# First stage of a two-layer transformer kernel: who reverses x, who squares the half-angle sine, and in what order TensorE turns and multiplies

## The edit

ScalarE makes the eight reversed copies in place of GpSimd, four before it copies the turned tiles of x and four after. ScalarE also squares the half-angle sine and turns it into cosine, which takes one small and two 128 x 768 operations off VectorE's chain; VectorE now waits for ScalarE's cosine at the point where it waited for the sines. TensorE turns the first four reversed tiles ahead of the tiles of x, and both kinds go through four banks in place of two; only four reversed tiles are left between taps(0) and taps(1). VectorE masks a whole reversed tile in one instruction in place of four, and masks the first four ahead of adding the skip term D to the taps. The first Hankel rows come in two reads of four positions each, which puts five reads in place of four, and the first loads of the key cache wait for the third read in place of the second.

```diff
--- before.py
+++ after.py
@@ -171,7 +171,7 @@
         sin_arg, sin_ok = sem("sin_arg"), sem("sin_ok")
         taps_in, taps_ps, taps_cp, taps_sb, pad_out, taps_out = (sem(n) for n in (
             "taps_in", "taps_ps", "taps_cp", "taps_sb", "pad_out", "taps_out"))
-        hank_in = [sem(f"hank_in{i}") for i in range(4)]
+        hank_in = [sem(f"hank_in{i}") for i in range(5)]
         xrev_ok = sem("xrev_ok")
         xf_done, xt_done, xf_cp, xr_cp = sem("xf_done"), sem("xt_done"), sem("xf_cp"), sem("xr_cp")
         conv_done, conv_cp = sem("conv_done"), sem("conv_cp")
@@ -261,6 +261,14 @@
         A_Z1, A_RH, A_SM = 0, 44 * KB, 48 * KB
         A_ZT = 36 * KB
 
+        HANKEL = ((0, 4), (4, 4), (8, 8), (16, 8), (24, 8))
+
+        def reversed_bank(t):
+            return (2, 3, 4, 7)[t % 4]
+
+        def turned_x_bank(t):
+            return (0, 1, 5, 6)[t % 4]
+
         def token_weights(m):
             return wide(A_ if m >= 8 else M_, (A_Z1 if m >= 8 else M_U) + (m % 8) * 512)
 
@@ -340,7 +348,7 @@
                 for e in range(8):
                     sp.dma_start(v(M_, (M_FB + i) * SLOT + e * R0, [512, 4], [1, R0]),
                                  dap(ffnB, (8 * i + e) * HID * R0, [[R0, P], [P * R0, 4], [1, R0]])).then_inc(slot_in[i], 16)
-            sp.wait_ge(hank_in[1], 16)
+            sp.wait_ge(hank_in[2], 16)
 
 
             def key_load(i, half):
@@ -547,12 +555,6 @@
                 pts(maskr[:, j * B:(j + 1) * B], lenf[:, :], cst[:, C_FR + j:C_FR + j + 1], ALU.is_gt, 1.0, ALU.mult).then_inc(mask_ok, 1)
 
 
-            pool.wait_ge(x_in, 16)
-            for t in range(NT):
-                nc.gpsimd.tensor_copy(v(M_, M_Y + t * HID, [P, NJ], [1, P]),
-                                      v(A_, A_X + t * HID + P - 1, [P, NJ], [-1, P])).then_inc(xrev_ok, 1)
-
-
             zeros = idxv[0:S, 0:P - 1].bitcast(F32)
             nc.gpsimd.memset(zeros, 0.0).then_inc(zero_ok, 1)
             pool.wait_ge(zero_ok, 1)
@@ -564,13 +566,14 @@
                 pool.wait_ge(taps_out, 16 * half + 16)
                 if half == 0:
                     pool.wait_ge(pad_out, 16)
-                for g in (0, 1) if half == 0 else (2, 3):
-                    if g == 1:
+                for g in (0, 1, 2) if half == 0 else (3, 4):
+                    first, n = HANKEL[g]
+                    if g == 2:
                         pool.wait_ge(taps_ps, 2)
-                    if g == 2:
+                    if g == 3:
                         pool.wait_ge(xt_done, NT)
-                    pool.dma_start(v(A_, g * 8 * 512, [512, 8], [1, 512]),
-                                   dap(kpad, g * 8 * KPAD, [[1, P], [KPAD, 8], [1, 512]])).then_inc(hank_in[g], 16)
+                    pool.dma_start(v(A_, first * 512, [512, n], [1, 512]),
+                                   dap(kpad, first * KPAD, [[1, P], [KPAD, n], [1, 512]])).then_inc(hank_in[g], 16)
 
 
             pool.wait_ge(conv_done, 8)
@@ -682,20 +685,18 @@
 
 
             def turn_x(t):
-                q = t % 2
-                if t >= 2:
-                    pe.wait_ge(xf_cp, t - 1)
+                if t >= 4:
+                    pe.wait_ge(xf_cp, t - 3)
                 for j in range(NJ):
-                    last = tp(bank(q, P, j * P), v(A_, A_X + t * HID + j * P, [1, P]))
+                    last = tp(bank(turned_x_bank(t), P, j * P), v(A_, A_X + t * HID + j * P, [1, P]))
                 last.then_inc(xf_done, 1)
 
             def turn_reversed(t):
-                q = t % 2
                 pe.wait_ge(xrev_ok, t + 1)
-                if t >= 2:
-                    pe.wait_ge(xr_cp, t - 1)
+                if t >= 4:
+                    pe.wait_ge(xr_cp, t - 3)
                 for j in range(NJ):
-                    last = tp(bank(2 + q, P, j * P), v(M_, M_Y + t * HID + j * P, [1, P]))
+                    last = tp(bank(reversed_bank(t), P, j * P), v(M_, M_Y + t * HID + j * P, [1, P]))
                 last.then_inc(xt_done, 1)
 
             def taps(g):
@@ -709,18 +710,19 @@
             pe.wait_ge(tp_act, 4)
             pe.wait_ge(tp_dve, 4)
             pe.wait_ge(x_in, 16)
+            pe.wait_ge(exp_arg, 1)
+            for t in range(NT // 2):
+                turn_reversed(t)
             for t in range(NT):
                 turn_x(t)
             pe.wait_ge(taps_in, 1)
+            pe.wait_ge(xf_cp, NT)
             taps(0)
-            for t in range(NT // 2):
+            for t in range(NT // 2, NT):
                 turn_reversed(t)
             taps(1)
-            for t in range(NT // 2, NT):
-                turn_reversed(t)
-
-
-            pe.wait_ge(xf_cp, NT)
+
+
             pe.wait_ge(xr_cp, NT)
             for n, landed in ((2, 192), (3, 144)):
                 slot_jobs(M_FB + n % 2, n, landed)
@@ -739,8 +741,9 @@
                 g, q = h // 4, h % 4
                 if q == 0 and g >= 4:
                     pe.wait_ge(conv_cp, g - 3)
-                if h % 8 == 0:
-                    pe.wait_ge(hank_in[h // 8], 16)
+                for i in range(5):
+                    if h == HANKEL[i][0]:
+                        pe.wait_ge(hank_in[i], 16)
                 for d in range(NJ):
                     last = mm(bank(4 + g % 4, (NJ - d) * B, q * P + d * B),
                               v(A_, h * 512 + d * P, [1, P]),
@@ -1180,12 +1183,25 @@
             act.wait_ge(sin_arg, 1)
             nc.scalar.activation(v(A_, A_BIG + 768, [1, 768]), v(A_, A_BIG + 3 * 768, [1, 768]), ACT.Sin).then_inc(sin_ok, 1)
             nc.scalar.activation(v(A_, A_BIG + 2 * 768, [1, 768]), v(A_, A_BIG + 3 * 768, [1, 768]), ACT.Sin, scale=0.5).then_inc(sin_ok, 1)
+            act.wait_ge(sin_ok, 2)
+            nc.scalar.activation(v(A_, A_BIG, [1, 768]), v(A_, A_BIG + 2 * 768, [1, 768]), ACT.Square).then_inc(sin_ok, 1)
+            act.wait_ge(sin_ok, 3)
+            nc.scalar.activation(v(A_, A_BIG + 2 * 768, [1, 768]), v(A_, A_BIG, [1, 768]), ACT.Copy, bias=1.0, scale=-2.0).then_inc(sin_ok, 1)
             all_jobs(1, lambda j: (wide(M_, M_BW + j * 512), bank(j)))
 
 
+            def reverse_rows(t):
+                copy(v(M_, M_Y + t * HID, [P, NJ], [1, P]),
+                     v(A_, A_X + t * HID + P - 1, [P, NJ], [-1, P])).then_inc(xrev_ok, 1)
+
+            act.wait_ge(x_in, 16)
+            for t in range(NT // 2):
+                reverse_rows(t)
             for t in range(NT):
                 act.wait_ge(xf_done, t + 1)
-                copy(v(x1T, t * P, [TOK, NJ], [1, P]), v(PS, (t % 2) * 512, [P, NJ], [1, P])).then_inc(xf_cp, 1)
+                copy(v(x1T, t * P, [TOK, NJ], [1, P]), v(PS, turned_x_bank(t) * 512, [P, NJ], [1, P])).then_inc(xf_cp, 1)
+            for t in range(NT // 2, NT):
+                reverse_rows(t)
             for half in range(2):
                 act.wait_ge(taps_ps, half + 1)
                 copy(v(A_, A_KQ + half * 512, [1, 512], rows=KQ), v(PS, (5 + half) * 512, [1, 512], rows=KQ)).then_inc(taps_cp, 1)
@@ -1593,11 +1609,10 @@
             link(tt(tmp(17), tmp(16), hi16(16), ALU.add))
             link(ve.reciprocal(tmp(17), tmp(17)))
 
-            dve.wait_ge(sin_ok, 2)
+            dve.wait_ge(sin_ok, 4)
             s1 = v(A_, A_BIG + 768 + 1, [NX, 16])
-            h1 = v(A_, A_BIG + 2 * 768 + 1, [NX, 16])
-            link(tt(tmp(10), h1, h1, ALU.mult))
-            link(tt(tmp(10), tmp(10), tmp(9), ALU.mult))
+            h1 = v(A_, A_BIG + 1, [NX, 16])
+            link(tt(tmp(10), h1, tmp(9), ALU.mult))
             link(stt(tmp(10), tmp(10), -2.0, tmp(8), ALU.mult, ALU.add))
             link(tt(tmp(11), s1, tmp(9), ALU.mult))
 
@@ -1611,8 +1626,6 @@
             link(stt(v(A_, A_T + 32 * 20, [16, 2], [1, 16]), v(A_, A_T + 32 * 20, [16, 2], [1, 16]), 2.0, v(A_, A_T + 32 * 17, [0, 2], [1, 16]),
                      ALU.mult, ALU.mult))
 
-            link(tt(big(2), big(2), big(2), ALU.mult))
-            link(ts(big(2), big(2), -2.0, ALU.mult, 1.0, ALU.add))
             dve.wait_ge(exp_ok, 1)
             link(tt(big(5), big(2), big(4), ALU.mult))
             link(stt(big(6), big(1), -1.0, big(4), ALU.mult, ALU.mult))
@@ -1637,16 +1650,22 @@
 
             dve.wait_ge(d_in, 16)
             dve.wait_ge(mask_ok, 2 * NJ)
-            for half in range(2):
+            def mask_reversed(t):
+                dve.wait_ge(xt_done, t + 1)
+                tt(v(M_, M_U + t * BT4, [TOK, NJ], [1, BT4], [B, S]), v(PS, reversed_bank(t) * 512, [P, NJ], [S, BT4], [1, S]),
+                   mk(NJ * B + t * BT4, [B, NJ], [1, BT4], [0, S]), ALU.mult).then_inc(xr_cp, 1)
+
+            def add_skip(half):
                 dve.wait_ge(taps_cp, half + 1)
                 k0 = v(A_, A_KQ + half * 512, [KR, S // 2], rows=1)
                 tt(k0, k0, v(stat, half * (S // 2), [1, S // 2], rows=1), ALU.add).then_inc(taps_sb, 1)
-                for t in range(half * 4, half * 4 + 4):
-                    dve.wait_ge(xt_done, t + 1)
-                    for j in range(NJ):
```

(10 more changed lines are left out.)

## The program it belongs to

```python
def _L0_cond_ref(u, length, log_dt, C, log_A_real, A_imag, D):
    mask = (jnp.arange(Lq) < length[:, None]).astype(u.dtype)
    u_m = u * mask[:, None, :]
    # kernel: A = -exp(log_A_real) + 1j*A_imag ; dtA = A*dt
    # K = 2*einsum('hn,hnl->hl', Cc*(exp(dtA)-1)/A, exp(dtA*l)).real
    kernel = _get_kernel(log_dt, C, log_A_real, A_imag, Lq)
    n = 2 * Lq
    y = jnp.fft.irfft(jnp.fft.rfft(u_m, n=n) * jnp.fft.rfft(kernel, n=n), n=n)[..., :Lq]
    y = y + u_m * D[:, None]
    return y * mask[:, None, :]

# x = x + L0_ffn(L0_cond(x))   16 experts of rank 64, top 2, with a base product
# x = x + L1_ffn(L1_cond(x))   paged attention with 32 heads, then 8 experts, top 2
```

## Where the time went without the edit

| | |
|---|---|
| time, median of 3 runs | 1400.9 us (1399.77 to 1402.15) |
| the profiled execution: time, span | 1399.45 us, 1397.6 us |
| PE busy | 1349.7 us (97%) |
| VectorE (DVE) busy | 940.2 us (67%) |
| ScalarE (ACT) busy | 952.4 us (68%) |
| GpSimd (POOL) busy | 599.5 us (43%) |
| mean granted TensorE clock | 0.988 |

### One profiled run, no edit

The page is one execution under the profiler, slowest core; times in us unless marked ns, Lnnn a source line. Parts: engine busy times, 40 slices in busy tenths (PEclk is TensorE's granted clock), DMA queues, the critical chain, the costliest instruction groups (busy, mean ns, idle before and its releaser), DMA issues.

```text
span 1397.6 us, 31186 instructions
## 1 busy us (share of the span) xinstructions
PE 1349.7 (97%) x8789; PEld 1210.6 (87%) x8789; DVE 940.2 (67%) x2781; ACT 952.4 (68%) x2768; POOL 599.5 (43%) x680
## 2 busy tenths in 40 slices
PE   4998799999999999999999999999999999999999
PEld 3875678888888887999999999999999998888876
DVE  6425456777667843888888888888888885333344
ACT  3112229999999964888998989899899885232331
POOL 3100002333333367867777777777777730000000
PEclk8899999999999999999999999999999999999999
DMA  6715864556564458888888888888898884354201
GB/s 189 275 40 146 248 210 164 184 161 212 170 192 139 155 180 289 293 292 281 272 293 294 308 291 284 286 286 287 304 301 294 278 277 140 90 172 131 102 1 61
DMA packets 233321, 299.35 MB, mean 214 GB/s; under 512 B 29130, under 2 KB 167946, under 8 KB 233266
## 3 DMA queue, kind: packets, MB, share of 16 engines
q1 hardware_dynamic: 202066, 193.93, 42.6%
q0 software_dynamic: 31200, 104.73, 22.6%
HBM read 236.59 MB, written 62.01 MB: 214 GB/s over the span
## 4 chain that ended last, share of the span: by engine, by line
PE 60%; issue 27%; POOL 7%; DVE 3%; DMA 1%; ACT 1%; POOLq 0%; SPq 0%; ACTq 0%; DVEq 0%
PE PS L656 51%; PE PS L653 9%; POOL x1T L586 4%; POOL A_ L608 2%; DVE R_ L1532 1%; DVE A_ L1529 1%; DMA M_<-in_L_cond_v_cache,idc 1%; DVE A_ L1532 1%; ACT R_ L1161 0%; DVE A_ L1535 0%; DMA A_<-in_L_cond_log_dt 0%; POOL M_ L630 0%; DVE M_ L1535 0%; POOL A_ L619 0%; DVE M_ L1532 0%
## 5 line engine op out<-in xcount | busy, mean ns | idle before, releaser
L656 PE MATMUL PS<-R_ 128*128 128x512 f32 (+2 forms) x3112 | 770.4, 391 | 2.2 <-DVE R_ L1532 1.8
L656 PEld LDWEIGHTS PS<-R_ 128*128 128x128 f32 (+1 forms) x3112 | 557.0, 188 | 94.8 <-issue 5.2
L1161 ACT ACTIVATE M_<-PS 128x512 f32<-128x512 f32 (+1 forms) x487 | 269.3, 554 | 136.6 <-PE PS L653 68.9
L1532 DVE TENSOR_TENSOR R_<-A_,R_ 128x416 fp32r<-128x416 f32 (+1 forms) x344 | 229.5, 669 | 170.4 <-ACT R_ L1161 168.2
L1161 ACT ACTIVATE R_<-A_ 128x416 fp32r<-128x416 f32 (+1 forms) x344 | 202.4, 598 | 163.1 <-PE PS L656 151.6
L653 PE MATMUL PS<-cst,M_ 128*128 128x128 f32 x1632 | 258.3, 280 | 20.8 <-DMA M_<-in_L_cond_k_cache 6.0
L608 POOL DMA_INDIRECT A_<-scratch_kT,idc x212 | 221.2, 1043 | 59.8 <-issue 55.5
L586 POOL TENSOR_TENSOR x1T<-x1T 128x512 f32<-128x512 f32 x80 | 103.1, 1289 | 309.9 <-DVE x1T L1532 309.8
L653 PEld LDWEIGHTS PS<-cst,M_ 128*128 128x128 f32 x1632 | 197.5, 145 | 32.0 <-issue 10.5
L656 PE MATMUL PS<-M_ 128*128 128x128 f32 (+1 forms) x1344 | 197.1, 290 | 3.9 <-DVE x1T L1529 1.9
L656 PE MATMUL PS<-M_,A_ 128*128 128x128 f32 (+3 forms) x1536 | 198.8, 275 | 0.0
(11 more groups left out here) (107 smaller groups left out, 1066.0 us busy)
## 6 DMA issues: line engine op xcount, KB each, us to landing
A_<-scratch_kT SPq DMA_DIRECT2D x300, 128.0 KB
scratch_qT<-M_ SPq DMA_DIRECT2D x32, 512.0 KB, 3.0
M_<-scratch_qT SPq DMA_DIRECT2D x32, 512.0 KB
scratch_oT<-M_ SPq DMA_DIRECT2D x30, 512.0 KB
A_<-scratch_oT SPq DMA_DIRECT2D x8, 1920.0 KB, 10.5
A_<-scratch_kpad POOLq DMA_DIRECT2D x4, 2048.0 KB, 12.1
M_<-in_L_cond_k_cache SPq DMA_DIRECT2D x8, 1024.0 KB, 9.7
scratch_kT<-A_ SPq DMA_DIRECT2D x8, 1024.0 KB, 5.2
```

The lines of the kernel that those rows point to most:

```text
L656: return nc.tensor.matmul(o, l, r, start=start, stop=stop)
L1161: return nc.scalar.activation(o, i, ACT.Copy)
L1532: return ve.tensor_tensor(o, a, b, op)
```

## Measured

Change in run time: +1.0%.

The changed kernel takes 1413.9 us in the median of five executions (1411.25 to 1420.32), against 1401.9 us for the kernel before on the same chip: a ratio of 1.010, with a 95% interval of 1.007 to 1.013. It is slower by about 12 us in the medians. The profiled execution is the slowest of the five, so that its own difference, 20.9 us of span, is above the median's.

A forecast was written before the change was run, and what follows sets the result against it. TensorE's order was taken to set the end, its convolution starting at 53.67 us. Gains of 0.6 + 3.6 + 4.2 + 2 = 10.4 us at most, less 1.5 for Hankel rows, gave about 9 us: 1392 us, between 1389 and 1396.5.

The forecast's parts named there:

- VectorE's chain loses 1.75 us, but taps(0) starts only 0.6 us earlier, since ScalarE's longer queue comes first: Ahead of taps(0): coefficients ready near 30.9 us, last tile of x out near 32, so 0.6 us gained.
- TensorE holds the full clock through the stage, so that the taps and the turns between them shrink: From taps(0) to the convolution: 2.4 GHz, taps save 3.6 us, turned blocks 4.2 and about 2 us more.
- The Hankel rows take back 1.5 us: At the convolution: last two reads leave near 53 us, rows wanted some 9 us earlier; 1.5 us taken off the gain.
- The clock is a matter of the taps and turns only: Unstated assumption: the low clock was counted from 32.6 to nearly 48 us, with no term for it within the convolution.
- Every later stage follows the convolution in a fixed order, so that what is saved there reaches the end: Behind the convolution: TensorE's order sets the end, so the gain of about 9 us carries through.
- The rival in the prediction: First stage: TensorE stays at 1.2 GHz, ScalarE's queue delays taps(0), Hankel rows hold up the convolution; 1400 us, no change 0.06.

## Looking back

### Why the prediction was wrong

The forecast was a gain of 9 us, to 1392 us, with a chance of 0.93 for faster; the kernel came out slower by about 12 us, at 1413.9 against 1401.9 us. Two things make up the 21 us between a gain of 9 and a loss of 12, and the prediction had nothing for the first and 1.5 us for the second.

The main cause of the loss is outside the stage that was changed: VectorE stands still further on, which costs 8 to 10 us. The change removes 27 of VectorE's instructions, so that its loop over the projection chunks begins behind 367 instructions of its program in place of 394 (waits and register steps not counted). From then on VectorE stands still at each of the two jumps back of that loop, for 4.3 to 4.7 us and once more for 1.6 to 1.7. With 27 idle memsets put back ahead of the loop the stops are gone and the kernel takes 1404.0 us. With nothing but a shorter VectorE program on the kernel before (one masking instruction in place of four, 24 fewer), the stops appear and the kernel takes 1409.9 us against 1400.4. The loss was removed in one direction and brought in by the other.

That VectorE waits for loads of instructions in the stops is the author's reading of the profiles and not shown: no run tests it apart. The profiles name no engine or transfer that VectorE waits for. The queue q14, which they call "instruction", has two packets in the microsecond 342 to 343, within the first stop, and five between 360 and 420 us, around the second, where the kernel before has none. Over the whole execution it has 36 packets in each of the three kernels with stops and 26 in each of the five without. And the stops come and go with the length of the program ahead of the loop, whether the loop is reached early or late. Which length between 370 and 394 is the first without stops no run shows, nor why that length decides. In the trace of the changed kernel the stops stand once per jump back, 64.3 us apart (345.10 and 409.36 us).

The second cause is in the stage, and it is worth about 11 us: with the stops padded away the kernel takes 1404.0 us, 3.6 us more than the kernel before it was measured beside, and with GpSimd's second store of taps also put ahead of the third read of Hankel rows it takes 1392.8, which is 7.8 us less. As the change stands, the 8.2 us by which the convolution starts earlier are lost again within the convolution, to a granted clock of 0.50 (34 us of it in the profiled execution) and to rows that come late.

Step by step:

- *VectorE's chain loses 1.75 us, but taps(0) starts only 0.6 us earlier, since ScalarE's longer queue comes first.* Right in what holds it, mis-sized by 0.6 us: it started at 32.67 us, against 32.64 before, behind a wait of 1.10 us for ScalarE's copies of x, which the change put ahead of taps(0).
- *TensorE holds the full clock through the stage, so that the taps and the turns between them shrink.* Right: a half of the taps took 2.02 us in place of 3.59, the granted clock was 1.00 from the taps up to the convolution, and TensorE was ready for the convolution at 43.6 us, as forecast. It started at 45.51 us, 8.2 us earlier than before.
- *The Hankel rows take back 1.5 us.* This step failed: moving the store alone is worth about 11 us. The wait for the first rows was 1.9 us, near the forecast. The last two reads left at 53.4 us, as forecast, because the second store of taps stood on the same queue behind 4 MB of reads and landed 12.2 us after the end of its issue. Where the convolution started at full clock (two traces, with two filler products of TensorE, whose results nobody reads, in the wait ahead of it), this was a wait of 3.8 us at the seventeenth position, and the granted clock was then 0.50 for 7 to 10 us, so that the next four positions took 6.0 to 7.0 us in place of 3.76. In these two traces the convolution ended 0 to 1.5 us earlier than before the change, so that nearly all of the 8 us was spent there. Where the convolution ran at 0.50 from its start (two traces, without these products), the low clock took the gain and no position waited for these rows. With the filler products and the padding in both, moving the store took the kernel from 1404.1 to 1394.0 us, and its trace has neither the wait nor the low clock.
- *The clock is a matter of the taps and turns only.* This was the tacit assumption and it failed. TensorE waited 1.9 us for the first rows, and the clock was at 0.50 from 46 us on. In the profiled execution it stayed there for 34 us, with TensorE busy all the time, and the convolution ended 8 us late; in the trace with only the padding added, behind a wait of 1.4 us, it stayed for about 14 us, and the convolution ended 2.2 us early. With the two filler products in the wait, three traces out of three kept 1.00 at the start of the convolution; without them two of three fell, and the third, with a wait of 1.3 us and the store moved, kept 1.00. That the wait brings the fall is therefore likely and not shown, and filling it changed no median by more than 1.2 us. TensorE was busy for 34 us on end at 0.50 before the clock came back, where about 14 us went by in another execution of the same instructions: busy time in the profile did not tell when the clock would come back.
- *Every later stage follows the convolution in a fixed order, so that what is saved there reaches the end.* This step failed: the order is fixed, but VectorE's program in it was put at nothing, and its stops cost 6.8 and 5.1 us in the profiled execution and 8 to 10 us by the medians. Once the stops and the late reads were out of the way, the step held: the convolution ended 8.7 us earlier than before and the kernel took 7.8 us less, at 1392.8 us. That this is near the forecast of 1392 says nothing for the change as it was made.

The rival in the prediction, TensorE at the low clock through the whole stage and a time of 1400 us, named the clock and the Hankel rows, but put the low clock in the wrong place and had no term for VectorE's program. The chance of 0.93 was far too high: at full clock the seventeenth position was reached 8.4 us earlier than before and its rows were asked for only 2.1 us earlier, which takes more than 6 us off their margin.

What stays open: why the low clock lasts 34 us in one execution and about 14 in another of the same stage, how often a wait of 1.3 to 1.9 us brings it down, and which of the two ways, low clock from the start or late rows, took the gain in the executions that were not traced. The traces of the two padded kernels without the store moved are of their fastest executions (1396.9 and 1397.6 us, with medians near 1404), so that some 7 us of an ordinary execution stand in no trace.

### What to carry to other kernels

When a change adds or removes instructions ahead of a loop, look at each engine's idle time for "issue" just behind the loop's jumps; padding the program back to its old length is a cheap test, and here it was worth 8 to 10 us. When a stage is made faster, list the transfers that used to finish with room to spare, with when they are issued and what stands ahead of them on their queue: here the convolution started 8.2 us earlier and the last two reads of its rows were issued 1.7 us earlier, because a store of 32 KB stood behind 4 MB of reads on their queue and landed 12.2 us after the end of its issue. A wait of TensorE can cost more than its length: that of 3.66 us at VectorE's first stop cost 6.8 us, with a granted clock of 0.50 behind it (from 350 to 355 us). A few products that nobody reads, put in the wait, cost nothing clear of noise here (1394.0 against 1392.8 us) and came with a narrower spread, 3 us over six executions against 8 us over eight, too few to call it their doing.

### What the runs showed of the hardware

Two jumps back of VectorE's loop (140 instructions in a pass, waits and register steps not counted) cost 6.8 and 5.1 us of the kernel's time in one trace and none in another, with only 27 instructions more or fewer ahead of the loop; the queue "q14 instruction" moved 36 packets in each trace with the stops and 26 in each without. The granted clock stayed at 0.50 for 34 us in one trace, with TensorE busy all the time, and the convolution then took 7.04 us for four positions in place of 3.76. A store of 32 KB landed 12.2 us after the end of its issue with 4 MB of reads ahead of it on the same queue (the changed kernel), and 7.8 and 8.0 us after it with 2 MB ahead (the two kernels with the store moved).
